# The opening of a resampling layer: when its pieces are stored, which queue loads the first tiles, and when its filter matrices and a function table are loaded

**Profiler page.** One profiled execution on the slowest core, in us unless ns is written; L12 is line 12 of the kernel. 1 busy time (PEld: TensorE's weight loads), 2 busy tenths in 40 slices (PEclk: granted clock), 3 DMA queues, 4 the chain that ended last, 5 costly groups with the idle time before them and its releaser, 6 DMA issues.

```text
span 862.5 us, 20131 instructions; the slowest of 8 cores (849.5 to 862.5 us)
## 1 busy us (share of the span) xinstructions
PE 667.3 (77%) x8068; PEld 498.4 (58%) x8068; DVE 564.2 (65%) x1583; ACT 247.0 (29%) x601; POOL 333.3 (39%) x486
## 2 busy tenths in 40 slices
PE   0598499989998617857999998984057999388896
PEld 0573466679887516627666888873022333267794
DVE  3867578856658969785899475697752332744452
ACT  0312112223566533120222235755102221151110
POOL 3647258844634575360888156346000000100000
PEclk9998699989889557898999898975568999699999
DMA  8662201120000005621111590000099990078501
GB/s 212 170 75 59 64 23 46 51 91 1 2 2 2 0 0 126 92 68 35 40 49 41 118 183 4 4 4 2 24 210 197 175 182 2 0 143 159 109 11 33
DMA packets 113966, 60.58 MB, mean 70 GB/s; under 512 B 60934, under 2 KB 104561, under 8 KB 113745
## 3 DMA queue, kind: packets, MB, share of 16 engines
q1 hardware_dynamic: 113874, 59.30, 33.6%
HBM read 47.59 MB, written 8.72 MB: 65 GB/s over the span
## 4 chain that ended last, share of the span: by engine, by line
PE 58%; DVE 20%; ACT 6%; POOL 5%; SPq 4%; DMA 3%; issue 3%; DVEq 0%; ACTq 0%
PE bank L1140 6%; PE bank L1107 5%; PE bank L1210 4%; PE bank L1329 3%; PE bank L1347 3%; PE bank L1085 3%; PE bank L1119 3%; PE bank L1252 3%; PE bank L1314 2%; PE bank L1169 2%; DVE low_columns L395 2%; PE bank L1272 2%; PE bank L1267 2%; PE bank L1178 2%; PE bank L1067 2%
## 5 line engine op out<-in xcount | busy, mean ns | idle before, releaser
L767 POOL TENSOR_TENSOR columns<-columns 128x128 f32<-128x128 f32 (+1 forms) x264 | 118.8, 451 | 67.8 <-DVE columns L1506 65.5
L1506 DVE TENSOR_TENSOR columns<-bank,columns 128x384 f32<-128x384 f32 (+1 forms) x264 | 124.4, 544 | 14.7 <-PE bank L1107 14.6
L660 POOL TENSOR_TENSOR columns<-columns 128x132 f32<-128x132 f32 (+4 forms) x70 | 51.9, 742 | 121.9 <-DVE columns L1556 94.0
L779 POOL TENSOR_TENSOR low_columns<-low_columns 128x8 f32<-128x8 f32 (+1 forms) x32 | 64.0, 2004 | 14.9 <-DVE low_columns L368 13.1
L339 PE MATMUL bank<-low_columns 128*128 128x8 f32 (+2 forms) x72 | 15.1, 330 | 68.0 <-DVE low_columns L395 54.5
L1107 PE MATMUL bank<-columns,low_columns 96*128 96x384 bf16 (+1 forms) x264 | 61.8, 332 | 6.0 <-DVE columns L1506 1.8
L1140 PE MATMUL bank<-columns 128*32 128x128 f32 (+1 forms) x1584 | 57.2, 278 | 1.2 <-POOL columns L767 1.2
L922 ACT ACTIVATE columns<-bank,low_columns 128x128 f32<-128x128 f32 x128 | 48.0, 455 | 26.2 <-PE bank L1223 18.2
L816 POOL MEMSET columns<- 128x4160 f32 x1 | 3.6, 3564 | 132.8 <-DVE low_columns L1732 132.8
L339 PEld LDWEIGHTS bank<-low_columns 128*128 128x128 f32 x72 | 13.5, 264 | 70.1 <-DVE low_columns L395 36.3
L1252 PE MATMUL bank<-x_tiles,columns 128*128 128x512 f32 x64 | 34.9, 695 | 23.2 <-DMA x_tiles<-scratch_x 23.2
(11 more groups left out here) (214 smaller groups left out, 1491.3 us busy)
## 6 DMA issues: line engine op xcount, KB each, us to landing
x_tiles<-scratch_x SPq DMA_DIRECT2D x32, 268.0 KB, 6.9
columns<-in_w3r SPq DMA_DIRECT2D x14, 520.0 KB, 10.2
columns<-in_w3i SPq DMA_DIRECT2D x14, 520.0 KB, 11.5
columns<-scratch_xb SPq DMA_DIRECT2D x32, 192.0 KB
scratch_xn<-columns SPq DMA_DIRECT2D x8, 512.0 KB, 3.5
columns<-scratch_xn SPq DMA_DIRECT2D x8, 512.0 KB, 10.7
x_tiles<-scratch_x SPq DMA_DIRECT2D x32, 67.0 KB, 5.8
low_columns<-in_x SPq DMA_DIRECT2D x4, 512.0 KB, 7.6
```

Of the source, the lines that this page charges most:

```text
L660: link(nc.gpsimd.tensor_tensor(o, a, b_, op), gp, "pool")
L767: nc.gpsimd.tensor_tensor(form(1), form(0), form(1), add).then_inc(S["comb_ready"], 1)
L779: nc.gpsimd.tensor_tensor(r, r, at(ROOT, [[0, n]]), ALU.pow).then_inc(S["rstd_ready"], 1)
L1506: v.tensor_tensor(sb[:, o:o + n], bank[(0, 1, 2, 7)[c % 4]][:, 0:n], sb[:, x:x + n], mult).then_inc(S["bx_ready"], 1)
```

**Starting point.**

| | us |
|---|---|
| three timed runs | 898.76, 862.21, 861.93 |
| median | 862.21 |
| time of the profiled execution | 864.29 |
| its span on the slowest core (core 5) | 862.5 |
| spans of the eight cores | 849.5 to 862.5 |
| mean granted TensorE clock, core 5 | 0.865 of full speed |

**Task.**

```python
x = x + _L0_conv_ref(_gn(x), ...)
x = x + _L1_conv_ref(_gn(x), ...)
x = x + _L2_conv_ref(_gn(x), bias, up_filter, dn_filter)
x = x + _L3_conv_ref(_gn(x), weight_real, weight_imag)

def _L2_conv_ref(x, bias, up_filter, dn_filter):
    x = (x + bias).reshape(B * C, 1, H, W)
    x = jnp.repeat(jnp.repeat(x, 2, axis=2), 2, axis=3)
    x = _conv_same(x, up_filter)
    x = jax.nn.leaky_relu(x, negative_slope=0.2) * sqrt(2)
    x = _conv_same(x, dn_filter)
    return x[:, :, ::2, ::2].reshape(B, C, 128, 128)
```

**Change tried.** The stores of each piece signal a semaphore of their own, and `load_tiles` waits for the piece that it reads, not for all five. Group 0 is loaded after piece 1 is stored, group 1 after piece 2. Group 0's 128-row tiles are loaded from ScalarE's queue in 16 transfers, four for each of the four types of tile, and TensorE waits for each type by itself. The 161 matrix loads and the four stores of the zero edges are issued in layer 1, behind its weights. ScalarE runs one square root on one column ahead of the layer.

```diff
@@ sync: load_tiles
-                sp.wait_ge(S["xp2_stored"], 16 * 3 * (g + 1 if g < 2 else len(PIECES)))
+                sp.wait_ge(S[f"xp2_stored{piece_of(g)}"], 48)      # piece_of(g) = g if g < 2 else 1 + g // 2
...
-                half = ROWS2 * 2 * NLX
-                for q in range(4):
-                    src = bass.AP(tensor=scratch_x2, offset=half * (q % 2) + SLOT * g + q // 2, ap=[[NLX, 32], [2 * TR * NLX, NB], [1, SLOT - 2]])
-                    sp.dma_start(...).then_inc(S[f"tiles_loaded{g % 2}"], 16)
+                if g:
+                    for q in range(4):
+                        src = bass.AP(tensor=scratch_x2, offset=tile_offset(g, q), ap=[[NLX, 32], [2 * TR * NLX, NB], [1, SLOT - 2]])
+                        sp.dma_start(...).then_inc(S[f"tiles_loaded{g % 2}"], 16)
@@ sync: for L in range(NL), behind the layer's weights
+                if L:
+                    sp.wait_ge(S["lines_stored"], 16)
+                    load_matrices()
+                    sp.wait_ge(S["zeros_set"], 1)
+                    store_edges()
@@ sync: layer 2
             for c in range(3):
                 load_weights(c)
-            sp.wait_ge(S["lines_stored"], 16)
-            load_matrices()
-            sp.wait_ge(S["zeros_set"], 1)
-            store_edges()
             sp.wait_ge(S["pads_ready"], 1)
             for i, (n0, n1) in enumerate(PIECES):
                 sp.wait_ge(S["xp2_raw"], i + 1)
...
-                sp.dma_start(...).then_inc(S["xp2_stored"], 16)       # three stores
-                if i == 0:
+                sp.dma_start(...).then_inc(S[f"xp2_stored{i}"], 16)   # three stores
+                if i == 1:
                     sp.wait_ge(S["edges_stored"], 64)
-                if i < 2:
-                    load_tiles(i)
+                    load_tiles(0)
+                if i == 2:
+                    load_tiles(1)
@@ scalar
+            nc.scalar.activation(sb[:, SPARE:SPARE + 1], sb[:, EPSC:EPSC + 1], ACT.Sqrt)
             act.wait_ge(S["pads_ready"], 2)
             whole_round(act, "act", 32)
+            act.wait_ge(S["edges_stored"], 64)
+            act.wait_ge(S["xp2_stored0"], 48)
+            for t in range(4):
+                for q in range(4):
+                    src = bass.AP(tensor=scratch_x2, offset=tile_offset(0, q) + 2 * TR * NLX * t, ap=[[NLX, 32], [8 * TR * NLX, 4], [1, SLOT - 2]])
+                    act.dma_start(at_part(x_tiles, SLOT * t + 32 * q * x_tiles.shape[1], [[4 * SLOT, 4], [1, SLOT - 2]], 32), src).then_inc(S[f"first_loaded{t}"], 16)
@@ tensor: up(g)
-                pe.wait_ge(S[f"tiles_loaded{g % 2}"], 64 * (g // 2 + 1))
+                if g:
+                    pe.wait_ge(S[f"tiles_loaded{g % 2}"], 64 * (g // 2 + g % 2))
                 for t in range(4):
                     if g:
                         pe.wait_ge(S["y_ready"], 4 * (g - 1) + t + 1)
+                    else:
+                        pe.wait_ge(S[f"first_loaded{t}"], 64)
```

More of the change, by code:

```diff
@@ L202, in build @@
         ROOT = BI + 32
-        assert ROOT + 1 <= NLOW
+        SPARE = ROOT + 1
+        assert SPARE + 1 <= NLOW
         XA = NLOW
@@ L303, in build @@
             first_in first_psum first_factors root_set power_in rstd_ready pre_gelu gelu_ready out_factors out_ready x_done
-            taps_loaded lines_made lines_stored mats_loaded bias_loaded zeros_set edges_stored xp2_raw xp2_stored pads_ready
-            tiles_loaded0 tiles_loaded1 rest_loaded0 rest_loaded1 up_psum up_copied y_ready dn_psum dn_copied dn_summed
+            taps_loaded lines_made lines_stored mats_loaded bias_loaded zeros_set edges_stored xp2_raw xp2_stored0 xp2_stored1 xp2_stored2 xp2_stored3 xp2_stored4 pads_ready
+            first_loaded0 first_loaded1 first_loaded2 first_loaded3 tiles_loaded0 tiles_loaded1 rest_loaded0 rest_loaded1 up_psum up_copied y_ready dn_psum dn_copied dn_summed
             out2_psum x2_done
@@ L496, in all_blocks, with tile_offset, piece_of @@
             return pat(bk, 0, [[NU2, 16], [1, NU2]])
+        def tile_offset(g, q):
+            return ROWS2 * 2 * NLX * (q % 2) + SLOT * g + q // 2
+        def piece_of(g):
+            return g if g < 2 else 1 + g // 2
         def modes_at(u, j, half):
@@ L504, in load_tiles @@
             def load_tiles(g):
-                sp.wait_ge(S["xp2_stored"], 16 * 3 * (g + 1 if g < 2 else len(PIECES)))
+                sp.wait_ge(S[f"xp2_stored{piece_of(g)}"], 48)
                 if g >= 2:
                     sp.wait_ge(S["up_psum"], 4 * (g - 1))
-                half = ROWS2 * 2 * NLX
-                for q in range(4):
-                    src = bass.AP(tensor=scratch_x2, offset=half * (q % 2) + SLOT * g + q // 2, ap=[[NLX, 32], [2 * TR * NLX, NB], [1, SLOT - 2]])
-                    sp.dma_start(at_part(x_tiles, NB * SLOT * (g % 2) + 32 * q * x_tiles.shape[1], [[SLOT, NB], [1, SLOT - 2]], 32), src).then_inc(S[f"tiles_loaded{g % 2}"], 16)
+                if g:
+                    for q in range(4):
+                        src = bass.AP(tensor=scratch_x2, offset=tile_offset(g, q), ap=[[NLX, 32], [2 * TR * NLX, NB], [1, SLOT - 2]])
+                        sp.dma_start(at_part(x_tiles, NB * SLOT * (g % 2) + 32 * q * x_tiles.shape[1], [[SLOT, NB], [1, SLOT - 2]], 32), src).then_inc(S[f"tiles_loaded{g % 2}"], 16)
                 for t in range(4):
@@ L618, in _ @@
                 rows = lambda half, c, off, dims: bass.AP(tensor=scratch_x2, offset=((half * ROWS2 + HALO) * 2 + c) * NLX + off, ap=[[2 * NLX, H], *dims])
-                sp.dma_start(rows(0, 0, lo, [[NLX, 2], [1, hi - lo]]), at(XP + NLX + lo, [[NLX, 2], [1, hi - lo]])).then_inc(S["xp2_stored"], 16)
-                sp.dma_start(rows(1, 0, lo, [[1, hi - lo]]), at(XP + 3 * NLX + lo, [[1, hi - lo]])).then_inc(S["xp2_stored"], 16)
+                sp.dma_start(rows(0, 0, lo, [[NLX, 2], [1, hi - lo]]), at(XP + NLX + lo, [[NLX, 2], [1, hi - lo]])).then_inc(S[f"xp2_stored{i}"], 16)
+                sp.dma_start(rows(1, 0, lo, [[1, hi - lo]]), at(XP + 3 * NLX + lo, [[1, hi - lo]])).then_inc(S[f"xp2_stored{i}"], 16)
                 first = max(lo, 1)
-                sp.dma_start(rows(1, 1, first - 1, [[1, hi - first]]), at(XP + first, [[1, hi - first]])).then_inc(S["xp2_stored"], 16)
-                if i == 0:
+                sp.dma_start(rows(1, 1, first - 1, [[1, hi - first]]), at(XP + first, [[1, hi - first]])).then_inc(S[f"xp2_stored{i}"], 16)
+                if i == 1:
                     sp.wait_ge(S["edges_stored"], 64)
-                if i < 2:
-                    load_tiles(i)
+                    load_tiles(0)
+                if i == 2:
+                    load_tiles(1)
             for u in range(2, NU):
```

**After the run.** Change in run time: -0.57%.

| | before | after |
|---|---|---|
| median, us | 863.83 (12 runs) | 858.29 (12 runs) |
| ratio, after to before | | 0.9943, 95% interval 0.9917 to 0.9970 |
| span of the profiled execution, slowest core, us | 862.5 | 856.4 |
| spans of its eight cores, us | 849.5 to 862.5 | 843.0 to 856.4 |
| mean granted clock on the slowest core | 0.865 | 0.864 |

The change made the kernel 0.6% faster, about 4.9 us. The forecast was 855.3 us, from a base of 862.21 us: 6.9 us won. The time lies inside the range of 850 to 860 us, and the gain is clear, but smaller than forecast.

What follows compares the result with a forecast made beforehand. It took TensorE's wait in layer 2's opening, for tiles going through DRAM on one queue, as the limit. 5.30, 2.29 and 1.28 us make 8.9; less about 2, 6.9 us off 862.21 gives 855.3 us, range 850 to 860.

Steps and rivals of the forecast that it cites:

- TensorE is full behind the third group, so what is won before it reaches the end: Layer 2 from the third group's start: TensorE busy 48.00 of 48.00 us, so earlier gains should reach the kernel's end.
- The wait of 5.30 us goes: Layer 2's opening: TensorE's 5.30 us wait before the third group vanishes, its loads issued at about 640 us, not 649.49.
- The lower clock behind the wait goes too, 2.29 us: Third group's filter in layer 2: runs in 3.70 us like the group before, not 5.99, winning 2.29 us.
- The table load leaves the path, 1.28 us: Opening of layer 2: the table load no longer delays the work there, winning 1.28 us.
- The matrices cost nothing in layer 1: Filter matrices' new place: free, since SyncE's queue is empty there from 188.6 to 326.6 us.
- ScalarE's sixteen loads bring group 0 at about the same time, so nothing is counted: Layer 2's group 0: sixteen small loads deliver its tiles about when they came before; counted as no gain or loss.
- what could turn the gain into a loss: Matrices' tiny transfers or ScalarE's sixteen issues delay layer 1 or group 0 beyond the gain: 866 us, no separate chance given.
- the expected 8.9 us: Gain in layer 2's opening before the deduction: wait 5.30 us, lower clock 2.29 us and table load 1.28 us.
- About 2 us off, because the DMA engines are full: From 640 us on: full DMA engines may bring third and fourth groups' tiles late; about 2 us deducted from the gain.

**Why the prediction was nearly right, and where it went wrong.**

The main cause of the measured 0.6% is the order of SyncE's queue. Before, the queue stood still for 11.3 us in the opening until stores had landed, with work for later pieces behind it. With the new order put alone into the kernel before, the third group of tiles was filtered 3.7 us earlier (53.43 in place of 57.10 us from the layer's first statistics row, mean of the eight cores; 4.6 us earlier on the six cores that ran at the higher clock), and with table and matrices early in both, 3.8 us earlier (51.55 in place of 55.38 us). The whole change brought 5.16 us at that place. This is shown by the stage times and not by the timed runs: the ratio of the order alone was 1.0045 (0.9979 to 1.011). The execution's end came 4.4 us earlier, counted from the same row, and the timed ratio of 0.9943 is 4.9 us.

The steps of the forecast, one by one:

- **TensorE is full behind the third group, so what is won before it reaches the end.** Right. From the third group to layer 3 the gain stays at 5.16 us; between the third and the eighth group both kernels take 50.93 us.
- **The wait of 5.30 us goes.** Right for the wait itself. TensorE's idle time just before the third group's filter was 3.2 to 5.3 us on the eight cores before, 4.7 us on the mean, and is 0.25 to 0.36 us after. The forecast had the slowest core's wait, 0.6 us more than the mean. It also had the third group's loads at about 640 us by the old clock, 32.7 us after the layer's first row, behind "the second piece of eight images". By the code they wait for the first such piece and for group 0's filter, and the filter came last: they were issued at 35.8 us on the mean, as that filter was late (42.7 us before; 32.8 and 33.0 us with four loads for sixteen).
- **The lower clock behind the wait goes too, 2.29 us.** Right. The stretch from the third group's first to its last filter fell from 6.34 to 4.19 us, 2.15 us, and each of the eight cores ran it in 4.2 us.
- **The table load leaves the path, 1.28 us.** Right: with table and matrices alone moved, the third group's first filter came 1.29 us earlier.
- **The matrices cost nothing in layer 1.** Right: SyncE's queue had issued them by 300.8 us and had nothing else until 327.6 us, and layer 1 took 290.0 to 291.3 us on every core, no more than on the quicker cores before (290.8 to 291.3).
- **ScalarE's sixteen loads bring group 0 at about the same time, so nothing is counted.** This is the step that failed. With the table 1.28 us earlier, group 0 should have been through 1.28 us earlier; it was through 1.93 us later, 3.2 us on the wrong side, and 2.7 us of that reached group 1 (1.44 us later instead of 1.28 earlier) and the start of the third group. The forecast named ScalarE's sixteen issues only as what could turn the gain into a loss, and counted nothing for a smaller cost. When the same bytes went in four transfers on the same queue, group 0's last filter started at 31.19 us in place of 34.58 us, and the third group was through 2.7 and 2.8 us earlier in two executions. That is the largest part of what was missing of the expected 8.9 us.
- **About 2 us off, because the DMA engines are full.** Nothing of it was due in the changed kernel: no core idled for more than 0.36 us before the third group. Two cores came there some 1.9 us later than the quickest, because group 1's filter ran at the lower clock for its first part (6.1 and 6.0 us from its first to its last matmul, for 4.2 us), while the third group's tiles had landed 5.0 and 2.9 us before they were used. With four loads for sixteen, group 0 was earlier and some waiting came back, 0.8 and 0.9 us on the mean of the cores in two executions. A share near 1 did not mean that the next tiles would be late by 2 us.

The two misses go against each other: the forecast left out some 2.7 us of loss and took off 2 us where nothing was due. Without these 2 us it would have said 853.3 us, so that 855.3 us came as near to the measured time as it did was luck in part. 6.9 us was forecast at the end and 4.9 us came, by way of 5.2 us at the third group. With four loads in place of sixteen the traces show 6.9 and 7.2 us at the end (248.71 and 248.38 us from the layer's first row, against 255.61 us). The timed ratio with them, 0.9912 (0.9877 to 0.9947), doesn't separate them from the changed kernel's 0.9943.

Why sixteen loads are late: their issue runs from 16.5 to 25.1 us after the first row, where four are issued from 16.3 to 18.4 us. In that stretch SyncE issues the stores of the next pieces, group 0's 32-row loads and, from 22.5 us on, group 1's loads of 268 KB each, ahead of ScalarE's last loads of 67 KB. The last of the sixteen landed at 31.5 us on the mean of the cores, 7.0 us after its own issue; the last of the four landed at 24.8 us, about when SyncE's loads of group 1 were first issued.

```profile
x_tiles<-scratch_x ACTq DMA_DIRECT2D x16, 67.0 KB, 5.4
```

This row gives, for the slowest core of the changed kernel, the median of 5.4 us from issue to landing of the sixteen. The run that put the old order back under the same sixteen loads shows both cases side by side. On four of its cores SyncE issued group 1's loads at 22.3 to 22.6 us, and the last of ScalarE's sixteen, issued at about 23.5 us, landed at 29.9 to 30.1 us. On the other four SyncE waited for a store until 23.4 to 23.8 us, and the last landed at 26.5 to 28.5 us. So the last small load landed some 2.5 us later where it was issued behind SyncE's large ones. Cores were compared here, and no run changed this alone; that the two queues share the DMA engines is the likely mechanism and was not measured by itself. The Trainium skill (DMA: Bandwidth & Descriptors, "Issuing engines are not separate DMA queues") says that transfers started by different engines interleave on the same 16 DMA engines and that a second issuing engine saves issue time only. The landings agree with the first. For the second, four loads on ScalarE in place of SyncE were issued from 16.2 us on in place of 18.9 us, ahead of the next stores, and the third group was through 2.4 us earlier (49.11 for 51.55 us).

Why putting the old order back cost only 1.0 us in the changed kernel (52.95 for 51.94 us) though the order alone is worth 3.7 us: with group 0 on ScalarE's queue SyncE's queue has less to carry, and the third group's loads are issued at 38.9 us even in the old order, where they are issued at 41.4 us with group 0's loads on SyncE. On the four cores with a late group 0 these loads were then in time, and the third group's last filter stands at 51.5 us on the mean, as in the changed kernel; on the four with an early group 0 TensorE idled for 4.8 to 5.9 us, the third group's filter took 5.7 to 7.1 us in place of 4.2 us, and its last filter stands at 54.4 us. So the new order and ScalarE's loads remove the same wait in part. One part undone in the full change would have put the order at a quarter of its worth.

**What to carry to other kernels.**

In a queue that serves both stores and loads, look for rows in which the queue itself waits for a store to land: put independent work between a store and the load that reads it, and wait for the piece that is read, not for all. Splitting a load so that its first part comes sooner pays only if the last part comes no later: here the first came 4.6 us earlier, the last 1.9 us later, and the last one counts, since the third group's loads wait for group 0's whole filter. To weigh the parts of a change, run each on the kernel before as well as undone in the kernel after, since parts that share a queue do not add up.

**What the runs showed of the hardware.**

- The same bytes in sixteen transfers instead of four, on the same queue, completed group 0's filters 3.4 us later beside another queue's traffic (34.58 for 31.19 us), though each issue took only 0.57 us (9.08 us for sixteen). The last transfer landed at 31.5 in place of 24.8 us.
- After the wait of 5.30 us TensorE came back at the lower of its two levels: granted clock 0.50 from 658 to 661 us in the kernel before, which is 1.2 GHz, after 1.00 until 655 us. The third group's filter took 5.99 us then, and 3.70 us behind waits of 0.26 and 0.33 us. So the wait cost 7.6 us and not 5.3. Not every wait did this: with table and matrices alone moved, two cores that idled for 3.2 and 3.4 us before the third group filtered it in 4.2 us from first to last matmul, and six that idled for 1.9 to 3.4 us took 5.8 to 7.2 us.
- A DMA share of 0.88 to 1.24 in windows of 3 us from 628 to 652 us, on the slowest core of the changed kernel, did not make the next tiles late: TensorE idled for 0.26 us before them there, and for 0.25 to 0.36 us on all eight cores.
